# First attention stage of a two-layer transformer kernel: the bias written into the score banks by ScalarE, the input statistics four tiles at a time

### What is the reference?

```python
def _L0_xattn_ref(x, y, attn_bias, Wq, bq, Wk, Wv, Wo, bo, scale_mul_log):
    ...
    q = _l2norm(q) * scale_mul
    k = _l2norm(k)
    attn = jnp.einsum('bhqd,bhkd->bhqk', q, k) + attn_bias
    attn = jax.nn.softmax(attn, axis=-1)
    oup = jnp.einsum('bhqk,bhkd->bhqd', attn, v)
    oup = oup.transpose(0, 2, 1, 3).reshape(B, Lq, C)
    return oup @ Wo + bo
...
    x = x + _L0_xattn_ref(_layernorm(x, axis=-1), ctx_1024, fside_SxS2_0, ...)
```

### Which lines change?

- TensorE: the ten identity products of a tile are gone. At the end of a step it multiplies a row of ones by a row of zeros into each score bank (three products, `start=True`), when VectorE has taken the tile before out of these banks. The products of queries and keys accumulate on what ScalarE then writes there, and stand later in the step, behind the query product.
- ScalarE: two copies a tile write the bias into the banks, between the copy of the transposed queries and the exponential of the tile before. The rounded copies of bias and identity are no longer made.
- VectorE: `bn_stats`, `bn_aggr` and the addition of epsilon are done for four tiles together, in steps 0 to 3. The copy of the slot numbers into the payload moves to GpSimd.
- GpSimd: one power for four tiles; the low half of the bias is no longer computed.

```diff
@@ GpSimd, step0
-                t = i
-                if 0 <= t < NT:
-                    s = t % 2
-
-                    pool.wait_ge(a["veA"], a.count("veA", t + 1))
-                    pool.tensor_tensor(rsA[s], veA[s], mhalf[:, 0:1], ALU.pow).then_inc(a["rsA"], 1)
+                if i < NT // 4:
+                    pool.wait_ge(a["veA"], a.count("veA", i + 1))
+                    pool.tensor_tensor(rs0[:, 4 * i:4 * i + 4], ve0[:, 4 * i:4 * i + 4], mhalf[:, 0:4], ALU.pow).then_inc(a["rsA"], 1)
...
+                    if t >= PB:
+                        pool.wait_ge(sent[t % PB], sent_count(0, t - PB))
+                    pool.tensor_copy(pay[t % PB][:, :, D:ROW].bitcast(I32), dest[:, t, :].unsqueeze(2)).then_inc(a["mark"], 1)
+                    pool.wait_ge(a["mark"], a.count("mark", t + 1))
                     pool.wait_ge(a["slot"], a.count("slot", t + 1))
@@ ScalarE, step0, between the copy of qT and the exponential
+                t = i - 5
+                if 0 <= t < NT:
+                    tile_bias = bias_sb[:, t % TPB, :]
+                    act.wait_ge(a["clear"], a.count("clear", 2 * t + 1))
+                    act.copy(S01, tile_bias.unsqueeze(1).unsqueeze(1).to_broadcast([P, 2, HB, KEYS]))
+                    act.wait_ge(a["clear"], a.count("clear", 2 * t + 2))
+                    act.copy(S2, tile_bias.unsqueeze(1).to_broadcast([P, H - 2 * HB, KEYS])).then_inc(a["seed"], 1)
@@ VectorE, step0
-                    dve.bn_stats(stA[s], x[:, t, :]).then_inc(a["bnA"], 1)
+                if i < NT // 4:
+                    for t in range(4 * i, 4 * i + 4):
+                        ins = dve.bn_stats(st0[:, t, :], x[:, t, :])
+                    ins.then_inc(a["bnA"], 1)
...
@@ TensorE, step0: at its head
-                t = i - 5
-                if 0 <= t < NT:
-                    s = t % 2
-
-                    pe.wait_ge(a["qT"], a.count("qT", t + 1))
-                    if t >= 1:
-                        pe.wait_ge(a["sub"], a.count("sub", t))
-                    b, tt = t // TPB, t % TPB
-                    for bank, (h0, n) in enumerate(zip(BANK_AT, BANK_HEADS)):
-
-                        for half in range(2):
-                            for o in range(0, n * KEYS, GK):
-                                w = min(GK, n * KEYS - o)
-                                mm(S[bank][:, o:o + w], ident_r[:, :], bias_r[:, half, tt, 0:w], start=half == 0 and o == 0, stop=False)
...
@@ TensorE, step0: behind the query product
+                t = i - 5
+                if 0 <= t < NT:
+                    s = t % 2
+
+                    pe.wait_ge(a["qT"], a.count("qT", t + 1))
+                    pe.wait_ge(a["seed"], a.count("seed", t + 1))
+                    b = t // TPB
+                    for bank, (h0, n) in enumerate(zip(BANK_AT, BANK_HEADS)):
+                        for g, h, e in BANK_PARTS[bank]:
+                            ins = mm(S[bank][:, (h - h0) * KEYS:(e - h0) * KEYS], qT[s][:, g * P:(g + 1) * P],
+                                     keys0[:, b, h * KEYS:e * KEYS], start=False, stop=e == h0 + n)
+                    ins.then_inc(a["S"], 1)
@@ TensorE, step0: behind the value products, then behind the rank products
+                t = i - 4
+                if 0 <= t < NT:
+                    if t >= 1:
+                        pe.wait_ge(a["subA"], a.count("subA", t))
+                    for bank in range(2):
+                        ins = mm(S[bank][:, 0:HB * KEYS], ones_b[0:1, :], zeros_b[:, :], start=True, stop=False)
+                    ins.then_inc(a["clear"], 1)
...
+                t = i - 4
+                if 0 <= t < NT:
+                    if t >= 1:
+                        pe.wait_ge(a["sub"], a.count("sub", t))
+                    w = (H - 2 * HB) * KEYS
+                    mm(S[2][:, 0:w], ones_b[0:1, :], zeros_b[:, 0:w], start=True, stop=False).then_inc(a["clear"], 1)
```

More of the change, by code:

```diff
@@ L100, in bass_xattn_moe_two_layers @@
             keys0 = sb_early("keys0", [P, NBATCH, HK], F32R)
-            bias_r = sb_early("bias_r", [P, 2, TPB, GK], F32R)
             qT_both = sb_early("qT", [P, 2, NG * P], F32R)
@@ L120, in bass_xattn_moe_two_layers @@
         ident = sb("ident", [P, P])
-        ident_r = sb("ident_r", [P, P], F32R)
         mask16 = sb("mask16", [P, H])
@@ L136, in bass_xattn_moe_two_layers @@
         ones1 = sb("ones1", [1, E])
+        zeros_b = sb("zeros_b", [1, HB * KEYS], BF16)
         empty = sb("empty", [P, 4, ROW])
@@ L186, in two @@
             return [t[:, 0], t[:, 1]]
+        st0, mv0 = sb("st0", [P, NT, 6]), sb("mv0", [P, NT, 2])
+        ve0, rs0 = sb("ve0", [P, NT]), sb("rs0", [P, NT])
         stA, mvA, veA, rsA, xnA = two("stA", [P, 6]), two("mvA", [P, 2]), two("veA", [P, 1]), two("rsA", [P, 1]), two("xnA", [P, D])
@@ L264, in bass_xattn_moe_two_layers @@
                 "oh", "picks", "bef", "rank", "rsel", "slotf", "slot"]
-        ONLY0 = ["q", "qb", "qsq", "qss", "qsm", "qr", "qn", "hi", "lo", "Tq", "qT", "on", "To", "oT", "Wo"]
+        ONLY0 = ["q", "qb", "qsq", "qss", "qsm", "qr", "qn", "hi", "lo", "Tq", "qT", "on", "To", "oT", "Wo", "seed", "subA", "mark", "clear"]
         ONLY1 = ["c1", "comb", "ffg", "th", "gg", "ffh", "fo", "den", "norm", "scr"]
@@ L271, in bass_xattn_moe_two_layers @@
                 "klo": 1, "kT": NBATCH, "keys0": NBATCH, "v": 1, "vT": 1, "vblk": 2, "vblko": 2, "vtp": NBATCH * CH,
-                "vals0": NBATCH * 3, "ones": 1, "identr": 1, "bhi": 1, "blo": TPB, "scl": 1, "scm": 1,
+                "vals0": NBATCH * 3, "ones": 1, "scl": 1, "scm": 1,
                 "cbn": 1, "cmv": 1, "cve": 1, "crs": 1, "cn": 1, "cT": 1, "cTs": 1, "kv1": 2, "kT1": 1, "vT1": 1,
@@ L276, in bass_xattn_moe_two_layers @@
         PRO1 = ["fv", "foldT", "fT", "vals1", "vals1o"]
+        STATS = ["bnA", "mvA", "veA", "rsA"]
         att0 = Stage("a", BOTH + ONLY0)
-        again = {n: (att0[n], NT) for n in BOTH}
+        again = {n: (att0[n], NT // 4 if n in STATS else NT) for n in BOTH}
         again.update({n: (att0[o], NT) for n, o in zip(ONLY1, ONLY0)})
@@ L404, in _ @@
             pool.memset(ones1[:, :], 1.0)
+            pool.memset(zeros_b[:, :], 0.0)
             pool.memset(mhalf[:, :], -0.5)
@@ L439, in _ @@
             pool.tensor_tensor(crs[:, :], cve[:, :], mhalf[0:KEYS, 0:NBATCH], ALU.pow).then_inc(pro["crs"], 1)
[L440 to L447, removed]
             def values():
@@ L557, in _ @@
                         values()
-                    if l == 0 and i == 1:
-                        low_bias()
                 moe(l)
@@ L585, in _ @@
             act.wait_ge(ld["bias"], 16)
[L586 to L591, removed]
             act.wait_ge(ld["l1"], 16 * 10)
@@ L860, in step0 @@
                     dve.tensor_scalar(qsm[s], qss[s], NORM_FLOOR, None, ALU.max).then_inc(a["qsm"], 1)
-                t = i - 1
-                if 0 <= t < NT:
-                    s = t % 2
-                    dve.wait_ge(a["bnA"], a.count("bnA", t + 1))
-                    dve.bn_aggr(mvA[s], stA[s]).then_inc(a["mvA"], 1)
                 t = i - 2
@@ L868, in step0 @@
                     s = t % 2
-                    dve.wait_ge(a["rsA"], a.count("rsA", t + 1))
-                    dve.tensor_scalar(xnA[s], x[:, t, :], mvA[s][:, 0:1], rsA[s], ALU.subtract, ALU.mult).then_inc(a["xnA"], 1)
+                    dve.wait_ge(a["rsA"], a.count("rsA", t // 4 + 1))
+                    dve.tensor_scalar(xnA[s], x[:, t, :], mv0[:, t, 0:1], rs0[:, t:t + 1], ALU.subtract, ALU.mult).then_inc(a["xnA"], 1)
                 t = i - 4
@@ L902, in step0 @@
                     dve.tensor_tensor(prob[s][:, 0:2 * HB * KEYS].rearrange("p (b h k) -> p b h k", b=2, h=HB), S01,
-                                      mx[s][:, 0:2 * HB].rearrange("p (b h) -> p b h", b=2).unsqueeze(3).to_broadcast([P, 2, HB, KEYS]), ALU.subtract)
+                                      mx[s][:, 0:2 * HB].rearrange("p (b h) -> p b h", b=2).unsqueeze(3).to_broadcast([P, 2, HB, KEYS]), ALU.subtract).then_inc(a["subA"], 1)
                     dve.tensor_tensor(prob[s][:, 2 * HB * KEYS:HK].rearrange("p (h k) -> p h k", k=KEYS), S2,
@@ L932, in step0 @@
                     dve.tensor_scalar(veD[s], mvD[s][:, 1:2], EPS, None, ALU.add).then_inc(a["veD"], 1)
[L933 to L937, removed]
                 t = i - 8
@@ L943, in step0 @@
                                       topi[s][:, 0:2].unsqueeze(2).to_broadcast([P, 2, E]), ALU.is_equal).then_inc(a["oh"], 1)
-                    dve.tensor_copy(pay[t % PB][:, :, D:ROW].bitcast(I32), dest[:, t, :].unsqueeze(2))
                     dve.wait_ge(a["oh"], a.count("oh", t + 1))
                     dve.tensor_tensor(picks[s], oh[s][:, 0, :], oh[s][:, 1, :], ALU.add).then_inc(a["picks"], 1)
-                t = i
-                if 0 <= t < NT:
-                    s = t % 2
-                    dve.bn_stats(stA[s], x[:, t, :]).then_inc(a["bnA"], 1)
+                if i < NT // 4:
```

(14 more changed lines are left out.)

### What does the profiler show before the change?

The page is one execution under the profiler, slowest core; times in us unless marked ns, Lnnn a source line. Parts: engine busy times, 40 slices in busy tenths (PEclk is TensorE's granted clock), DMA queues, the critical chain, the costliest instruction groups (busy, mean ns, idle before and its releaser), DMA issues.

```text
span 564.8 us, 11017 instructions
## 1 busy us (share of the span) xinstructions
PE 485.5 (86%) x3176; PEld 389.1 (69%) x3176; DVE 358.5 (63%) x1226; ACT 249.3 (44%) x580; POOL 309.9 (55%) x388
## 2 busy tenths in 40 slices
PE   2797999999997599998579999999997399999950
PEld 1565999999985366565348888888896167677740
DVE  3834898988873333333477999999996434344427
ACT  3444656555551455554324343343532155555520
POOL 5355668888744246666233567667666334545530
PEclk9958998989996699999789999999999599999995
DMA  8999940000006522221100001140000122122107
GB/s 226 378 339 334 360 140 20 20 16 15 20 20 210 181 68 76 65 73 39 56 20 9 20 30 34 36 166 10 20 11 29 41 58 54 52 58 57 30 16 218
DMA packets 43024, 51.20 MB, mean 91 GB/s; under 512 B 7810, under 2 KB 28605, under 8 KB 42840
## 3 DMA queue, kind: packets, MB, share of 16 engines
q1 hardware_dynamic: 37087, 41.65, 23.4%
q0 software_dynamic: 4544, 8.44, 4.6%
q10 hardware_dynamic: 1336, 0.43, 0.4%
HBM read 23.05 MB, written 28.35 MB: 91 GB/s over the span
## 4 chain that ended last, share of the span: by engine, by line
PE 59%; DVE 12%; issue 10%; POOL 10%; DMA 4%; ACT 4%; SPq 1%; POOLq 0%; DVEq 0%; ACTq 0%
PE ps L1536 7%; PE ps L1546 6%; PE ps L1408 5%; PE ps L1476 5%; PE ps L1499 5%; POOL ys L541 3%; PE ps L1453 3%; PE ps L1332 3%; PE ps L1555 3%; PE ps L1491 2%; DMA ys<-ysb,back 2%; PE ps L1501 2%; POOL qr L494 2%; PE ps L1299 1%; PE ps L1334 1%
## 5 line engine op out<-in xcount | busy, mean ns | idle before, releaser
L541 POOL DMA_INDIRECT ys<-ysb,back x78 | 76.3, 978 | 81.4 <-DVE ysb L1222 49.0
L1211 DVE TENSOR_TENSOR big<-ps,region_b 128x512 f32<-128x512 f32 x39 | 27.0, 692 | 45.3 <-PE ps L1536 43.3
L1546 PEld LDWEIGHTS ps<-w2b,big 128*128 128x128 f32 x312 | 37.8, 191 | 25.8 <-issue 25.8
L494 POOL TENSOR_TENSOR qr<-qsm,mhalf 128x16 f32<-128x16 f32 x16 | 47.4, 2964 | 2.6 <-DVE qsm L860 2.4
L487 POOL DMA_INDIRECT rows<-pays,slots x32 | 33.7, 1054 | 27.1 <-DVE slots L1001 20.7
L737 ACT COPY big<-ps 128x256 f32<-128x256 f32 (+1 forms) x78 | 36.8, 472 | 18.8 <-PE ps L1555 10.4
L1546 PE MATMUL ps<-w2b,big 128*128 x312 | 42.5, 279 | 2.8 <-ACT big L737 2.5
L515 POOL DMA_INDIRECT rows<-pays,slots x32 | 32.7, 1023 | 20.5 <-DVE slots L1066 14.5
L506 POOL TENSOR_TENSOR pp<-pp,rden 128x1232 f32<-128x1232 f32 x16 | 36.0, 2251 | 13.7 <-DVE x L1044 10.3
L729 ACT ACTIVATE big<-big 128x512 f32<-128x512 f32 x39 | 24.6, 631 | 41.5 <-DVE big L1211 36.7
L1536 PE MATMUL ps<-region_b,xsT 128*128 x78 | 41.7, 618 | 0.0
(11 more groups left out here) (267 smaller groups left out, 1281.6 us busy)
## 6 DMA issues: line engine op xcount, KB each, us to landing
rows<-empty SPq DMA_DIRECT2D x68, 258.0 KB, 4.3
xs<-rows SPq DMA_DIRECT2D x78, 64.5 KB
region_b<-in_L_ffn_W_dram SPq DMA_DIRECT2D x2, 1024.0 KB, 10.1
region_a<-in_L_ffn_W_dram SPq DMA_DIRECT2D x1, 2048.0 KB
yb_all<-ys SPq DMA_DIRECT2D x16, 128.0 KB, 2.0
region_b<-in_L_ffn_b_dram SPq DMA_DIRECT2D x1, 2048.0 KB
keys<-ys SPq DMA_DIRECT2D x8, 256.0 KB
ys<-ysb,back POOLq DMA_INDIRECT x78
```

Of the source, the lines that this page charges most:

```text
L494: pool.tensor_tensor(qr[s], qsm[s], mhalf[:, 0:H], ALU.pow).then_inc(a["qr"], 1)
L541: pool.indirect_dma_start(ys[l][:, :], bass.IndirectOffsetOnAxis(back[j % XB][:, 0:1], 0), ysb[j % 2], None, bounds_check=2 * T - 1, oob_i ...
L1546: ins = mm((MC, MD)[s][:, 0:D], hT[s][:, k * P:(k + 1) * P], w2[:, expert[t], k, :], start=k == 0, stop=k == nk - 1)
```

### How fast was the old version?

| | before |
|---|---|
| time, median of 3 (range) | 576.11 us (573.02 to 582.19) |
| profiled execution, its own time | 566.86 us |
| profiled execution, span of the trace | 564.8 us |
| mean granted clock of TensorE | 0.916 |
| TensorE products, busy (share) | 485.5 us (86%) |
| VectorE, busy (share) | 358.5 us (63%) |
| GpSimd, busy (share) | 309.9 us (55%) |
| ScalarE, busy (share) | 249.3 us (44%) |
| TensorE, busy from 93 to 109 us | 15.83 of 16 us, clock 0.96 |
| VectorE, busy from 93 to 109 us | 14.30 of 16 us |
| GpSimd, busy from 93 to 109 us | 13.20 of 16 us |
| ScalarE, busy from 93 to 109 us | 9.04 of 16 us |

### What was predicted before the run?

TensorE was taken as the bound. Its new waits less saved work, some 2.2 us for 12 tiles and 1 us for three, made near 29 us; less 2 (prologue) and 3 (clock), +24 us: 600 us, range 585 to 613.

### What happened to the run time?

Slower: a run takes 9.5% more time than it did.

| | before | after |
|---|---|---|
| time, median | 571.73 us (10 runs) | 625.63 us (10 runs, 621.0 to 627.22) |
| ratio | 1 | 1.0947 (95% interval 1.0896 to 1.0998) |
| profiled execution, its own time | 566.86 us | 630.41 us |
| span of the trace | 564.8 us | 628.7 us |
| mean granted clock of TensorE | 0.916 | 0.875 |

Each ratio takes a kernel against those executions of the kernel before, timed beside it, that lay within 1.5% of their fastest, so it can differ from the quotient of two medians.

A forecast was written before the change was run, and what follows sets the result against it.

The forecast's parts named there:

- The mechanism that was named: Attention stage: ScalarE's bias copies wait for clearing products and precede the exponential; transposes start about 3.05 us later, TensorE stalls 1.9 us.
- the size of the loss for each tile: Attention stage: some 2.2 us a tile for the 12 tiles with a query product, 1 us for the three last.
- the term for the clock: TensorE's products: 3 us off the total for faster products where TensorE's clock recovers.
- the wait of the query product: Attention stage: the normalized tile's copy for the query product comes behind the exponential, about 0.4 us more stall.
- TensorE sets the pace: Attention stage, where the change acts: TensorE has nearly no gap and sets the pace, some 7.5 us a tile.
- The late place of the scores: Scores stand behind the query product, so row maximum, query bias and query transposes come about 0.8 us later.
- The grouped statistics [...] relieve VectorE, which does not set the pace: VectorE: grouped statistics and the payload copy moved to GpSimd relieve it, but it isn't the limit; no time was counted.
- less 2 for the shorter prologue: Prologue, ahead of the first scores: it gets shorter, taking 2 us off the total.
- The sum of saved work: TensorE: identity products of 1.44 us a tile become zero products of about 0.6 us, saving some 0.85 us.

### Why was the prediction right on the side and wrong on the size?

Forecast were 600 us (585 to 613), slower by 4%; measured were 625.63 us, slower by 9.5%.

The main cause of the measured outcome is that each step of the attention stage became one serial chain with idle time of TensorE in it, where three engines had worked near their limit side by side (7.5 us a tile before, 10.8 after). Either of two moves is enough for most of it: on a kernel with only the statistics grouped, at 581.7 us, moving the score products behind the transposes and the query product alone gave 625.7 us, and having ScalarE write the bias alone (with its clearing products), the scores at their old place, gave 616.2 us. The whole change took 625.6 us. And the idle time costs more than itself, for TensorE's products behind it run at half rate: filling one wait with useless products took the 616.2 us kernel to 593.8 us (ratios to the kernel before 1.0715 and 1.0414).

- The mechanism that was named is there, and its timing came out nearly to the number: clearing products, copies of 0.93 and 0.35 us, exponential 1.17 us, and only then the transposes that read it, some 3 us behind the start of the clearing products. On the chain, late scores, maximum, query bias and query transposes follow, as was said. ScalarE waits on TensorE, and TensorE on ScalarE.
- The step that failed is the size of the loss for each tile, and in it the term for the clock: "less [...] 3 for faster products where TensorE's clock recovers". The prediction expected TensorE's clock to recover in a kernel that stalls it; it fell. The granted clock in the middle of the stage went from 0.93 to 0.72, and the transposes, the query product and the scores behind the stall took 1.12, 0.43 and 1.21 us. With useless products put into the waits ahead of them they took 0.44, 0.22 and 0.66 us. An estimate from these: 1.4 us a tile more on the chain, about 1.2 us of it by the half rate and the rest for starting behind a wait (four of the same transposes at half rate, without a wait ahead, took 0.85 us); less some 0.4 us that was counted for the wait of the query product and now hides behind the slow transposes. That is 15 us over the stage where -3 us stood. No run separates this share in the changed kernel: with six useless products a step it took 623.3 us, gain and price about even.
- In the profiled execution, 63.9 us longer, the miss splits so: the attention stage added 49 us where 26 us were forecast (the first twelve intervals between tiles are 3.5 us longer each, forecast 2.2; the last three 2.5 us, forecast 1), the first scores came 9.1 us later where 2 us earlier was forecast, and what follows the stage added 5.8 us where nothing stood.
- "TensorE sets the pace" was half the picture. Its 47.56 busy us of 48 hid that VectorE had 42.88 and GpSimd 40.08. The late place of the scores was counted as 0.8 us behind the exponential. It costs by itself, without ScalarE's bias: in the kernel with grouped statistics late scores alone took a tile from 7.95 to 10.93 us. At the head of the step the scores ran while VectorE did 1.6 us of work behind the value products; placed late, they leave TensorE idle there. Both chains are about as long, so that putting the exponential ahead of the bias copies gave back only 14.5 us (611.1 us).
- "The grouped statistics [...] relieve VectorE, which does not set the pace", counted as nothing: alone they made the kernel 2% slower (581.67 us, ratio 1.0206, 1.0098 to 1.0314). Why stays open.
- "less 2 for the shorter prologue": the first scores came 9.1 us later in the profiled run, and in all kernels with grouped statistics 2.6 to 9.1 us later. Part is the statistics: eight of VectorE's instructions stand on the chain ahead of the query's sum of squares, from 46.6 to 47.8 us. Another part is TensorE's rate: unchanged pairs of products for the second layer's keys took 1.40 us in the changed kernel's profile and 0.80 us in that of the kernel before.
- The sum of saved work was sound: clearing took 0.51 us for two banks, against 1.44 us of identity products on the chain. But TensorE's own work no longer set the time.

The Trainium skill, "TensorE: Matmul & The Clock Gate", section "A second HAM failure mode: psum-queue depth-cycling", tells of a bf16 kernel in which TensorE is idle for short times between groups of products so often that it swings between half and full clock. The traces of this case agree: the granted clock in the middle of the stage was 0.93 before and 0.72 after, and it rose from 0.68 to 0.87 when a wait was filled. Idle time is not all that goes with the half rate, though: from 96 to 144 us of the kernel before, with waits of 0.3 us in all, the transposes of the exponential took 0.98 and 1.06 us in two tiles instead of 0.60 us.

### What carries over to other kernels?

When a change takes work off the busiest engine but adds a wait of that engine for another, price two things beside the wait: what the engine's next products cost at half clock, and which work of others ran under the instructions that you move. In a software pipeline the place of a block in an engine's order is a cost of its own: test the move without the new feature, and the feature without the move, since two chains of equal length hide each other.

### What did the runs show of the hardware?

- Short waits went with half rate. From 96 to 144 us TensorE was busy 41.87 of 48 us in the changed kernel, and idle in waits of 0.1 to 0.9 us, most of them between the clearing products and the transposes. In these steps it worked at half rate through three to six groups of products a tile, and at full rate in the value products of the same tile (2.26 us for 20, as before); only the first tile's value products took 4.14 us.
- Added work made a kernel faster: ten passes of 128 columns a step, in a wait of some 1.1 us, took it from 616.2 to 593.8 us. Twenty-four passes a step in the changed kernel, of which the first eight ran at half rate themselves (2.01 us), cost 28 us (653.5 against 625.6 us).
- The granted clock of the profile and the durations don't always agree. In the changed kernel and three others it showed 0.98 to 1.00 from 20 to 50 us, and a group of four products for the second layer's keys took 1.7 us near 25 us; in the other six, the kernel before among them, it showed 0.67 to 0.72, and the same group took 1.1 us. The durations of like products are the safer measure.
